# An eight-layer audio tower on one core: PSUM banks shared out to front and back layers, mixtures that weight hidden units, tree gates on ScalarE

## The chip, the core and the metric

The kernel runs on one core of a Trainium2 chip. The metric is device time in microseconds (us) for one execution, the median of several runs. Engines are named PE (TensorE, matrix products; PEld is its loading of weights), DVE (VectorE), ACT (ScalarE), POOL (GpSimd) and SP (SyncE, which here only issues transfers). PSUM has eight banks of 128 partitions by 512 float32.

## The reference

A stack of four attention layers and four feed-forward layers, with residual sums, over 32 sequences of 128 tokens and 64 features. What matters here, cut down:

```
# mixtures (layers 0 and 1): 8 experts, the best 2 per token
w_full = normalised weights of the best two experts, 0 for the others
for e in range(8):
    y = y + w_full[..., e, None] * (gelu(xn @ W1[e] + b1[e]) @ W2[e] + b2[e])
# attention of layer 2: 8 heads of 32
scores = einsum("bhid,bhjd->bhij", q, k) * 32 ** -0.5
out = einsum("bhij,bhid->bhjd", softmax(scores), v) * sigmoid(x @ W_gate.T + b_gate)
h = x + out @ W_final.T + b_final
# feed-forward of layer 2: a tree of depth 7, one path per token
for i in range(8):
    out = out + (x @ w2s[node_i] + b2s[node_i]) * gelu(|x . w1s[node_i] + b1s[node_i]|)
    # node_i+1 = 2 * node_i + 1 + (score of node_i > 0)
```

The fourth feed-forward layer looks up values by products of keys; it is the second phase below.

## The kernel before, in words

A first part loads and splits weights: `load_weights` brings the tree's weights in pieces through five staging buffers and makes of each a high and a low half-precision part. Then a loop runs over 8 groups of 4 sequences (512 tokens). In each group one block holds all eight layers in turn: tokens, `layer0_attention`, `mixture` for layer 0, `layer1_attention`, `mixture` for layer 1, `layer2_attention`, `layer2_tree`, `layer3_attention`. Every engine has its own program, written out layer behind layer by `group`; semaphores carry each hand-over, and an engine does its program strictly in order. The residual `h` goes from layer to layer on VectorE, so the first operation of a layer (the moments of a normalisation, `L248`) needs the last sum of the layer before. When all groups are through, a second phase (`first_front`, `some_units`) does the lookup of layer 3; it takes from about 2204 us to the end and the change leaves its code alone.

The places that matter:

- `mixture`: hidden units are pairs of half-precision products (`L431`), in banks 2 and 3 by turns; ScalarE's gelu (`L470`) frees each; the expert outputs (`L450`, float32) go to four banks 4 to 7, two of them for each half of the experts; VectorE multiplies a bank of outputs by the expert weights (`L507`) and sums over experts (`L510`), four times, with sums into `h` (`L513`, `L514`, `L516`).
- `layer2_attention`: all score products (`L629`) of 8 turns (2 pairs of sequences by 4 strips of 32 rows) go to the eight banks; VectorE takes each bank's maximum (`L690`, `L691`), ScalarE the exponentials (`L665`), VectorE scales values by the reciprocal sums (`L695`, `L700`), PE mixes (`L640`) for a whole pair, with the four strips of 32 columns one after another in the innermost loop; then gate (`L705`) and output product (`L646`).
- `layer2_tree`: VectorE grows paths (`L1033`, `L1036`), PE multiplies them by node weights (`L876`) level by level, then in quarters for the last two levels; gates of a level are spread over partitions by PE (`L870`), copied by ScalarE (`L1000`), multiplied with the level's products by VectorE (`L1047`), and PE folds the result into one bank (`L898`).

A product of float32 stands as two records in a trace.

Of the kernel before, what the change touches and what calls it, by code (L numbers as in the profile page):

```python
# [23 lines left out]
ALU = mybir.AluOpType  # L24
# [17 lines left out]
QUARTERS = 4  # L42
# [28 lines left out]
def pack_columns():  # L71
# [7 lines left out]
        "m0_router": (FB, EXPERTS), "m0_b1": (128, EXPERTS // 2), "m0_w2": (128, EXPERTS * F),  # L79
        "m0_b2": (EXPERTS, F),  # L80
# [3 lines left out]
        "m1_b2": (EXPERTS, F),  # L84
# [11 lines left out]
def lay_out(inp):  # L96
# [18 lines left out]
    w2 = np.zeros((2, F, EXPERTS // 2, 2, F), f)  # L115
    for e in range(EXPERTS):
        w2[e % 2, :, e // 2, e % 2, :] = inp["L0_ffn_w2"][e]
    d["m0_w2"] = w2.reshape(128, EXPERTS * F)
    d["m0_b2"] = inp["L0_ffn_b2"]
# [5 lines left out]
    d["m1_b2"] = inp["L1_ffn_b2"]  # L125
# [107 lines left out]

class Norm:


    def __init__(self, m, name, src, dst, turned, bank=0, eps=LN_EPS, split=False):
        self.m, self.src, self.dst, self.turned, self.bank, self.eps = m, src, dst, turned, bank, eps
# [6 lines left out]
    def dve_normalize(self, v, link):  # L245
        m = self.m
        for b in range(GS):
            last = v.bn_stats(m.stats[:, b, :], self.src[:, b, :])  # L248
        link(last)
        for b in range(GS):  # L250
            last = v.bn_aggr(m.moments[:, b, :], m.stats[:, b, :])
        link(last)
        v.tensor_scalar(m.var[:], m.moments[:, :, 1], self.eps, None, ALU.add).then_inc(self.var, 1)  # L253
        v.wait_ge(self.std, 1)
        link(v.reciprocal(m.rstd[:], m.std[:]))
        for b in range(GS):
            last = v.tensor_scalar(self.dst[:, b, :], self.src[:, b, :], m.moments[:, b, 0:1],  # L257
                                   m.rstd[:, b:b + 1], ALU.subtract, ALU.mult)
        return last

    def act_root(self, a):
        a.wait_ge(self.var, 1)
        a.activation(self.m.std[:], self.m.var[:], ACT.Sqrt).then_inc(self.std, 1)  # L263
# [16 lines left out]
    def act_high(self, a):  # L280
        a.wait_ge(self.inps, 1)
        a.copy(self.m.split, self.m.ps[:, self.bank, :]).then_inc(self.high, 1)

    def dve_low(self, v):

        v.wait_ge(self.high, 1)
        low = self.m.split[F:128, :]
# [7 lines left out]

def layer0_tokens(nc, m, g):

    parts, sums, var, std, own = (m.sem("tok_" + x) for x in (
        "partial_moments", "moments_in_psum", "var", "std", "dve"))
    def vector(v):  # L300
        link = chain_of(v, own)
        v.wait_ge(m.window_loaded, 16)
        v.sem_clear(m.window_loaded)
        link(v.tensor_tensor(m.window[:], m.window[:], spread(m.w["tok_w"], 1, GS), ALU.mult))
        link(v.tensor_reduce(m.n[:], m.window[:].rearrange("p b (k f) -> p b f k", k=TAPS), AX.X, ALU.add))
        link(v.tensor_tensor(m.n[:], m.n[:], spread(m.w["tok_b"], 1, GS), ALU.add))
        for b in range(GS):
            last = v.bn_stats(m.stats[:, b, :], m.n[:, b, :])
        link(last)
        for b in range(GS):  # L310
            last = v.bn_aggr(m.moments[:, b, :], m.stats[:, b, :])
        link(last)

        link(v.tensor_copy(m.small[:, 0:GS], m.moments[:, :, 0]))
        link(v.tensor_tensor(m.small[:, GS:2 * GS], m.small[:, 0:GS], m.small[:, 0:GS], ALU.mult))
        v.tensor_tensor(m.small[:, GS:2 * GS], m.small[:, GS:2 * GS], m.moments[:, :, 1], ALU.add).then_inc(parts, 1)  # L316
# [3 lines left out]
        link(v.tensor_tensor(m.var[:], m.small[:, GS:2 * GS], m.small[:, 2 * GS:3 * GS], ALU.subtract))  # L320
        v.tensor_scalar(m.var[:], m.var[:], TOK_EPS, None, ALU.add).then_inc(var, 1)
        v.wait_ge(std, 1)
        link(v.reciprocal(m.rstd[:], m.std[:]))
        for b in range(GS):
            last = v.tensor_scalar(m.n[:, b, :], m.n[:, b, :], m.small[:, b:b + 1], m.rstd[:, b:b + 1],
                                   ALU.subtract, ALU.mult)
        link(last)
        link(v.tensor_tensor(m.n[:], m.n[:], spread(m.w["tok_gamma"], 1, GS), ALU.mult))
        link(v.tensor_tensor(m.n[:], m.n[:], spread(m.w["tok_beta"], 1, GS), ALU.add))
        link(v.scalar_tensor_tensor(m.n2[:], m.n[:], 0.0, spread(m.w["tok_alpha"], 1, GS), ALU.min, ALU.mult))  # L330
        link(v.scalar_tensor_tensor(m.h[:], m.n[:], 0.0, m.n2[:], ALU.max, ALU.add))

    def tensor(pe):
        pe.wait_ge(parts, 1)
        pe.matmul(m.ps[:, 0, 0:2 * GS], m.w["mean128"], m.small[:, 0:2 * GS], start=True, stop=True).then_inc(sums, 1)  # L335

    def scalar(a):
        a.wait_ge(var, 1)
        a.activation(m.std[:], m.var[:], ACT.Sqrt).then_inc(std, 1)
# [4 lines left out]
def layer0_attention(nc, m, g):  # L344

    norm = Norm(m, "l0a", m.h, m.n, m.nT)
    proj, copied, ucopied, scored, masked, mixed, mixed_sb, out, own = (m.sem("l0a_" + x) for x in (
        "projected", "a_and_b_copied", "u_copied", "scores", "scores_masked", "mixed", "mixed_copied", "out", "dve"))
    aT, bT = m.big[0:F, 0, :], m.big[0:F, 1, :]
    un, sT, mixT = m.big[:, 2, 0:GS * F], m.big[:, 3, :], m.big[0:F, 4, :]  # L350
    def tensor(pe):
        norm.pe_turn(pe)
        pe.wait_ge(norm.ready, 1)
        pe.matmul(m.ps[0:F, 1, :], m.w["wa"], m.nT[0:F, :], start=True, stop=True).then_inc(proj, 1)
        pe.matmul(m.ps[0:F, 2, :], m.w["wb"], m.nT[0:F, :], start=True, stop=True).then_inc(proj, 1)
        for b in range(GS):
            last = pe.matmul(m.ps[:, 3, b * F:(b + 1) * F], m.nT[:, b * T:(b + 1) * T], m.w["wu"], start=True, stop=True)
        last.then_inc(proj, 1)
        pe.wait_ge(copied, 2)
        for b in range(GS):  # L360
            at = slice(b * T, (b + 1) * T)
            last = pe.matmul(m.ps[:, 4, at], bT[:, at], aT[:, at], start=True, stop=True)
# [1624 lines left out]
```

## Time and profile before

| what | us |
|---|---|
| median of 3 runs | 4941.05 (4937.02 to 4946.09) |
| profiled execution | 4936.01 |
| its span in the trace | 4934.2 |
| first operation of the first group | 63.9 |
| from group to group | 267.7 |
| tokens, layer 0 attention, layer 0 mixture | 10.74, 18.00, 23.53 |
| layer 1 attention, layer 1 mixture | 15.84, 31.14 |
| layer 2 attention, tree, layer 3 attention | 39.63, 97.71, 27.15 |
| end of the group | 4.92 |
| busy PE, DVE, ACT over the span | 83%, 68%, 43% |

The stretches are those of the first group; each begins with the first VectorE operation of the layer. The shares of the last line are over both phases; the second, some 2630 us, is dense and hides how sparse the first is, so the first is read by stretches. PEclk in a view is the granted TensorE clock as a share of 2.4 GHz.

### The profile page before, as it was taken

The page shows a single profiled execution, that of the slowest core. Times are in us where ns is not written, and L with a number is a line of the kernel's source. Part 1 is how long each engine was busy: PE and PEld are TensorE (multiplying, and loading weights), DVE is VectorE, ACT ScalarE, POOL GpSimd, SP SyncE. Part 2 cuts the span into 40 slices and gives each one's busy share as a digit, 9 for nine tenths or more (in the row PEclk, how much of TensorE's full clock was granted, in tenths as well). Part 3 has the DMA queues.
Part 4 walks back from the last instruction along what each step waited for, and adds up shares of the span by engine and source line. Part 5 has one row for each costly group of instructions (what it writes and reads, how often), then busy time and mean ns, then how long its engine had stood idle before and what let it go on. Part 6 is the DMA issues. An engine that isn't in the chain of part 4 may idle for free. (4 is left out here: it accounts for less than half of the span.)

```text
span 4934.2 us, 54674 instructions
## 1 busy us (share of the span) xinstructions
PE 4079.1 (83%) x18432; PEld 2274.9 (46%) x18432; DVE 3349.6 (68%) x8896; ACT 2127.4 (43%) x3446; POOL 128.0 (3%) x268
## 2 busy tenths in 40 slices
PE   2675768575757667574999999999999999999998
PEld 1444444344434444442555544555545555455554
DVE  4555646464646555465777777777777777777786
ACT  2314131222223131412555555555555555555555
POOL 0000000000000000000000000000000000000000
PEclk9675858576767768586999999999999999999999
DMA  4000000000000000000000000000000000000000
GB/s 105 1 6 1 6 0 6 1 5 2 1 6 1 6 1 6 1 8 22 21 4 21 4 5 21 4 4 21 4 22 4 4 21 4 5 21 4 21 4 12
DMA packets 23348, 52.00 MB, mean 11 GB/s; under 512 B 10880, under 2 KB 19328, under 8 KB 20608
## 3 DMA queue, kind: packets, MB, share of 16 engines
q1 hardware_dynamic: 22640, 45.47, 3.0%
q8 instruction: 168, 2.75, 0.2%
q10 hardware_dynamic: 400, 2.62, 0.2%
q14 instruction: 140, 1.15, 0.1%
HBM read 47.04 MB, written 1.05 MB: 10 GB/s over the span
## 5 line engine op out<-in xcount | busy, mean ns | idle before, releaser
L1351 PE MATMUL ps<-wts,table 128*128 128x512 f32 x4096 | 1930.1, 594 | 0.0
L1470 DVE SCALAR_TENSOR_TENSOR wts<-ps,exps 128x1024 f32<-128x1024 f32 x1024 | 1253.8, 1224 | 543.6 <-issue 176.1
L1425 ACT ACTIVATE exps<-ps,shift 128x1024 f32<-128x1024 f32 x1024 | 1140.2, 1114 | 1085.2 <-PE ps L1337 1085.2
L1351 PEld LDWEIGHTS ps<-wts,table 128*128 128x128 f32 x4096 | 781.2, 191 | 643.6 <-issue 496.8
L1337 PE MATMUL ps<-mixes,sel 128*128 128x512 f16 x2048 | 616.0, 383 | 26.6 <-issue 13.9
L876 PE MATMUL ps<-path,tree_w 128*128 128x512 f16 x2040 | 483.2, 390 | 17.6 <-DVE path L1033 16.8
L1337 PEld LDWEIGHTS ps<-mixes,sel 128*128 128x128 f16 x2048 | 185.8, 100 | 354.4 <-issue 312.3
L1036 DVE TENSOR_TENSOR path<-path,turn 128x2048 f16<-128x2048 f16 (+2 forms) x264 | 301.5, 1180 | 46.5 <-DVE path L1036 25.8
L263 ACT ACTIVATE std<-var 128x4 f32<-128x4 f32 x80 | 16.4, 205 | 709.9 <-DVE var L253 709.9
L876 PEld LDWEIGHTS ps<-path,tree_w 128*128 128x128 f16 x2040 | 201.4, 102 | 242.9 <-DVE path L1033 19.8
L276 PE MATMUL ps<-packed,n 128*64 128x128 f32 x640 | 77.5, 421 | 163.9 <-DVE n L257 104.7
L268 PE MATMUL ps<-packed,n 128*64 128x128 f32 x128 | 34.0, 421 | 186.0 <-DVE n L257 186.0
L1033 DVE TENSOR_TENSOR path<-path 128x2048 f16<-128x2048 f16 (+2 forms) x136 | 149.8, 1141 | 14.1 <-PE ps L876 13.8
L1447 POOL COPY x<-input_all 128x512 f16<-128x512 f16 x66 | 40.3, 611 | 4274.0 <-POOLq L1958 2271.2
L276 PEld LDWEIGHTS ps<-packed,n 128*64 128x64 f32 x640 | 61.5, 219 | 183.0 <-DVE n L257 110.2
L1410 ACT COPY mixes<-ps 128x1024 f16<-128x1024 f16 x130 | 130.5, 1004 | 4.0 <-PE ps L1313 4.0
L450 PEld LDWEIGHTS ps<-packed,big 128*128 128x128 f32 x768 | 121.8, 234 | 15.6 <-issue 8.8
L335 PE MATMUL ps<-small,packed 128*128 128x8 f32 x16 | 4.8, 372 | 149.9 <-DVE small L316 149.9
L507 DVE TENSOR_TENSOR tree<-ps,gate 128x512 f32<-128x512 f32 x64 | 44.2, 691 | 119.2 <-PE ps L450 117.8
L450 PE MATMUL ps<-packed,big 128*128 128x64 f32 (+1 forms) x768 | 118.0, 313 | 0.0
L1000 ACT COPY big<-ps 128x512 f32<-128x512 f32 x64 | 37.5, 586 | 174.8 <-PE ps L870 174.8
L1313 PEld LDWEIGHTS ps<-ident,split 128*128 128x128 f16 x1040 | 69.6, 99 | 85.0 <-issue 73.0
(254 smaller groups left out, 5193.1 us busy)
## 6 DMA issues: line engine op xcount, KB each, us to landing
table<-table_dram SPq DMA_DIRECT2D x9, 2048.0 KB, 7.7
front<-head_dram SPq DMA_DIRECT2D x66, 128.0 KB, 2.1
path<-win_dram SPq DMA_DIRECT2D x9, 640.0 KB, 3.9
path<-tree_w_dram SPq DMA_DIRECT2D x11, 512.0 KB, 14.9
path<-tree_w_dram ACTq DMA_DIRECT2D x5, 512.0 KB, 21.9
path<-wide_dram SPq DMA_DIRECT2D x1, 1920.0 KB, 11.5
packed<-pack_dram SPq DMA_DIRECT2D x1, 1902.0 KB, 21.8
wo<-head_dram SPq DMA_DIRECT2D x64, 16.0 KB, 2.0
```

The costliest lines, as they stand in the source:

```text
L276: last = pe.matmul(self.m.ps[half * F:(half + 1) * F, self.bank, b * T:(b + 1) * T], self.dst[:, b, :], self.m.w["ident"], start=True, sto ...
L450: last = pe.matmul(m.ps[:, 4 + 2 * half + b // 2, (b % 2) * 4 * F + at:(b % 2) * 4 * F + at + wide], act[:, u, b * T:(b + 1) * T], w2[:, u ...
L507: link(v.tensor_tensor(weighted.rearrange("p (b e f) -> p b e f", b=2, e=4), m.ps[:, 4 + i, :].rearrange("p (b e f) -> p b e f", b=2, e=4) ...
L876: ins = pe.matmul(m.ps[:, bank[d], :], m.tree_w[:, place, :], m.path[:, path, :], start=first, stop=last)
L1033: ins = v.tensor_tensor(m.path[:, out, :], m.path[:, parents, :], m.path[:, rights, :], ALU.subtract)
L1036: ins = v.tensor_tensor(m.path[:, out, :], m.path[:, parents, :], spread(m.turn[:, turn, :], 1, n), ALU.mult)
L1313: last = pe.transpose(out[:, (i * GS + b) * T:(i * GS + b + 1) * T], m.split16[:, 2 * pair + i, b, :], m.ident16[:])
L1337: ins = pe.matmul(m.ps[:, c % 4, :], m.sel[:, e * 128:(e + 1) * 128], m.mixes[:, u % 2, c // SELECTORS, :], start=True, stop=True)
L1351: pe.matmul(m.ps[:, 4 + u % 2, :], m.table[:, table, c * 128:(c + 1) * 128], m.wts[:, (u * CHUNKS + c) % RING, :], start=c == 0, stop=c == ...
L1410: a.copy(m.mixes[:, q, 2 * pair:2 * pair + 2, :].rearrange("p i t -> p (i t)"), m.ps[:, 6, :].bitcast(F16)).then_inc(s["mixes"], 1)
L1425: a.activation(m.exps[:, at, :].rearrange("p k t -> p (k t)"), m.ps[:, at, :].rearrange("p k t -> p (k t)"), ACT.Exp, bias=m.shift[:, 0:1] ...
L1470: v.scalar_tensor_tensor(flat(m.wts[:, at, :]), flat(m.ps[:, sums, :]), 0.0, flat(m.exps[:, sums, :]), ALU.is_ge, ALU.mult).then_inc(s["we ...
```

## The change

Front layers (tokens to layer 2's attention) use banks 0 to 2 alone and buffers of their own (`room`, `front_stream`); the tree and layer 3's attention use banks 3 to 7 and `back_stream`. Each program is now a generator that yields due times, and `group` can merge a front list and a back list by these times. The call passes all eight layers as the first list and an empty second one, so that each layer still follows the one before it, also from group to group. In the mixtures one bank holds hidden units; the expert weights are turned, copied, spread over partitions by PE, and multiplied into the hidden units, so that all experts' outputs and biases add up in one bank. In layer 2's attention two banks hold scores, and mixing goes by turn. In the tree ScalarE copies products and scales the folded sums by the gates, and PE adds them by an identity product. Tree pieces are half the size when loaded (8 buffers), with the quarters of the last levels cut in two; the window of the next group is loaded in layer 2's attention instead of layer 3's.

```diff
-QUARTERS = 4
+QUARTERS = 8
...
 def mixture(nc, m, which):
...
+        def hidden_unit(u):
+            if u:
+                pe.wait_ge(acted, u)
...
             for part in range(2):
-                last = pe.matmul(m.ps[:, 2 + u % 2, :], w1[:, part, u * 128:(u + 1) * 128], m.split,
+                last = pe.matmul(m.ps[:, 0, :], w1[:, part, u * 128:(u + 1) * 128], s.split[:],
                                  start=part == 0, stop=part == 1)
...
+        def spread_unit(u):
+            if u:
+                pe.wait_ge(weighted, u)
+            pe.matmul(m.ps[:, 1, :], of_unit(u), m.weightsT[:], start=True, stop=True).then_inc(spreads, 1)
+
+        def add_unit(u):
+            pe.wait_ge(weighted, u + 1)
             for b in range(GS):
...
+                last = pe.matmul(m.ps[:, 2, b * F:(b + 1) * F], act[:, u, b * T:(b + 1) * T], w2[:, u * F:(u + 1) * F],
+                                 start=False, stop=u == units - 1 and b == GS - 1)
...
-            link(v.tensor_tensor(weighted.rearrange("p (b e f) -> p b e f", b=2, e=4),
...
-            link(v.tensor_reduce((m.n2, m.n)[half][:, seqs, :], weighted.rearrange("p (b e f) -> p b f e", b=2, e=4),
...
 def layer2_attention(nc, m, g):
...
+    score_bank = lambda i: 1 + i % 2
...
+            else:
+                pe.wait_ge(exped, 4 * (i - 1))
...
+        for i in range(turns + 2):
+            if i < turns:
+                yield score_at[i]
+                scores(i)
+            if i >= 2:
+                yield mix_at[i - 2]
+                mix(i - 2)
...
+        for i in range(turns + 2):
+            if i == 6:
+                yield mix_at[3] + 0.6
+                gate(0)
+            if i < turns:
+                yield score_at[i] + 0.8
+                maximum(i)
+            if i >= 2:
+                yield mix_at[i - 2] - 1
+                scale_values(i - 2)
...
-    buffers = 5
+    buffers = 8
...
 
-        def spread_gates(d):
-
...
+        def sums_of_levels():
+
+            for d in range(levels + 1):
+                if d < levels:
+                    yield done[d] + 1.5
+                    pe.wait_ge(level_copied, d + 1)
...
+                        last = pe.matmul(m.ps[:, 4, b * F:(b + 1) * F], m.product[:, d % 2, b * T:(b + 1) * T], m.halves[:],
+                                         start=True, stop=True)
...
+                    pe.matmul(m.ps[:, 3, 0:GS * F], m.w["ident"], m.gated[:, (d - 1) % 2].rearrange("p b f -> p (b f)"),
+                              start=False, stop=d == levels).then_inc(added, 1)
...
+                    for b in range(GS):
+                        last = a.activation(m.gated[:, (d - 1) % 2, b, :], m.ps[:, 4, b * F:(b + 1) * F], ACT.Copy,
+                                            scale=m.level_gate[:, d - 1, b:b + 1])
...
-            v.scalar_tensor_tensor(weighted[:, d % 2, :], m.ps[:, bank[d], :], 1.0 / (WSCALE * GSCALE), gates_of[:, d, :],
...
+        for _ in in_order(stream(back, STRETCH), stream(front, 1)):
+            pass
```

How rows stand on PE in layer 2's attention before, from the key and value products (`L609`, `L614`) to the output product:

```order
L609 MATMUL ps<-turn,wide_weights 128x512 x8
L614 MATMUL ps<-wide_weights,turn 128x256 x8
L629 MATMUL ps<-big 128x128 x32
L640 MATMUL ps<-path 32x128 x32
L646 MATMUL ps<-packed,big 128x64 x8
```

And after, where `L782` are scores and `L794` mixing:

```order
L742 MATMUL ps<-front_split,wide_weights 128x512 x8
L749 MATMUL ps<-wide_weights,front_split 128x256 x8
L782 MATMUL ps<-room 128x128 x12
L794 MATMUL ps<-room 32x128 x4
L782 MATMUL ps<-room 128x128 x4
L794 MATMUL ps<-room 32x128 x4
L782 MATMUL ps<-room 128x128 x4
...
L794 MATMUL ps<-room 32x128 x12
L809 MATMUL ps<-packed,room 128x64 x8
```

Scores of one turn and mixing of an earlier one now alternate. On VectorE, in the same layer after, a maximum (`L877`, `L878`) and a scaling of values (`L885`, `L888`) take turns:

```order
L877 TENSOR_REDUCE l2max<-ps 128x4
L878 TENSOR_SCALAR l2max<-l2max 128x4
L885 RECIPROCAL small<-l2sum 128x4
L888 TENSOR_TENSOR room<-room,small 128x4x32
L877 TENSOR_REDUCE l2max<-ps 128x4
L878 TENSOR_SCALAR l2max<-l2max 128x4
```

Before, all eight maxima stood ahead of the first scaling. On PE in layer 1's mixture before, hidden pairs (`L431`) and outputs (`L450`):

```order
L431 MATMUL ps<-turn,wide_weights 128x512 x6
L450 MATMUL ps<-packed,big 128x64 x4
L431 MATMUL ps<-turn,wide_weights 128x512 x2
L450 MATMUL ps<-packed,big 128x64 x4
L431 MATMUL ps<-turn,wide_weights 128x512 x2
L445 MATMUL ps<-packed,gate 8x128 x4
```

And after, with the transposes (`L518`), spreads (`L500`), bias products (`L532`) and adds (`L505`):

```order
L493 MATMUL ps<-front_split,wide_weights 128x512 x8
L518 MATMUL ps<-ident,weights 16x128 x4
L493 MATMUL ps<-front_split,wide_weights 128x512 x2
L500 MATMUL ps<-weightsT,twice 128x512
L532 MATMUL ps<-b_1,weightsT 128x64 x8
L493 MATMUL ps<-front_split,wide_weights 128x512 x2
L500 MATMUL ps<-weightsT,twice 128x512
L505 MATMUL ps<-packed,room 128x64 x4
```

Four hidden units stand ahead of the first transposes, and the first add stands behind six. On PE in the tree before, from level 2 on:

```order
L876 MATMUL ps<-path,tree_w 128x512 x4
L870 MATMUL ps<-ident,gate 128x128 x8
L962 MATMUL ps<-packed,tree 128x64 x8
L876 MATMUL ps<-path,tree_w 128x512 x24
L898 MATMUL ps<-halves,tree 128x64 x4
```

And after, with folds (`L1148`) and adds (`L1154`):

```order
L1081 MATMUL ps<-path,tree_w 128x512 x4
L1194 MATMUL ps<-packed,path 128x64 x8
L1148 MATMUL ps<-halves,product 128x64 x8
L1154 MATMUL ps<-gated,packed 128x256
L1081 MATMUL ps<-path,tree_w 128x512 x8
L1148 MATMUL ps<-halves,product 128x64 x4
L1154 MATMUL ps<-gated,packed 128x256
```

Two folds and an add now stand ahead of level 3.

## Rows read from the trace of the kernel before

**Rows 1.** The operations of one line: `L304`, first of a group.

```profile
L304 DVE TENSOR_TENSOR path<-path,packed x8: 1491/1493/1493, 63.9 to 1937.7; 128x1280 f32<-128x1280 f32 x8
```

**Rows 2.** Stretches by layer, first group; columns as in the first line.

```profile
core 0: us, PE busy (x) PEld busy (x) DVE busy (x) ACT busy (x) POOL busy (x), PEclk, DMA share, GB/s
...
92.63:116.16 23.53, 13.86 (x76) 10.87 (x76) 13.19 (x38) 8.56 (x12) 0.00 (x0) 0.97 0.00 1
116.16:132.00 15.84, 8.59 (x26) 5.11 (x26) 4.21 (x21) 6.02 (x14) 0.00 (x0) 0.50 0.00 1
132.00:163.14 31.14, 19.50 (x116) 15.58 (x116) 15.95 (x54) 11.40 (x17) 0.00 (x0) 0.66 0.00 1
163.14:202.77 39.63, 24.36 (x184) 16.84 (x184) 20.00 (x62) 17.38 (x72) 0.00 (x0) 0.59 0.00 0
202.77:300.48 97.71, 82.88 (x451) 46.89 (x451) 73.03 (x110) 16.03 (x25) 0.00 (x0) 0.86 0.00 1
```

**Rows 3.** Timeline of both mixtures: start, us, engine, line, operation, [idle before, releaser].

```profile
103.09 1.03 PE L431 MATMUL ps<-turn,wide_weights 128*128 128x512 f16 x2 [1.46 <-ACT big L470]
...
146.10 1.03 PE L431 MATMUL ps<-turn,wide_weights 128*128 128x512 f16 x2 [1.46 <-ACT big L470]
...
146.93 1.81 PE L450 MATMUL ps<-packed,big 128*128 128x64 f32 x8
147.17 0.69 ACT L470 ACTIVATE big<-ps,packed 128x512 f32<-128x512 f32 x1 [0.55 <-PE ps L431]
...
152.41 1.00 PE L450 MATMUL ps<-packed,big 128*128 128x64 f32 x8
...
154.34 0.69 DVE L507 TENSOR_TENSOR tree<-ps,gate 128x512 f32<-128x512 f32 x1 [9.34 <-PE ps L450]
...
155.06 1.05 DVE L510 TENSOR_REDUCE n<-tree 128x128 f32<-128x512 f32 x1
```

**Rows 4.** Timeline of layer 1's and layer 2's attention.

```profile
129.02 1.97 PE L553 MATMUL ps<-n,big 128*128 128x64 f32 x8 [0.68 <-ACT big L567]
...
179.79 5.00 PE L629 MATMUL ps<-big 32*128 32x128 f32 x64
...
181.68 0.69 DVE L690 TENSOR_REDUCE l2max<-ps 128x4 f32<-128x512 f32 x1
182.40 0.17 DVE L691 TENSOR_SCALAR l2max<-l2max 128x4 f32<-128x4 f32 x1
...
188.69 0.76 DVE L700 TENSOR_TENSOR path<-path,small 128x256 f32<-128x256 f32 x2
...
189.60 1.93 PE L640 MATMUL ps<-path 128*32 128x128 f32 x32 [4.81 <-DVE path L700]
...
198.60 3.68 PE L646 MATMUL ps<-packed,big 128*128 128x64 f32 x16 [1.47 <-DVE big L705]
202.31 0.42 DVE L707 TENSOR_TENSOR h<-h,ps 128x256 f32<-128x256 f32 x1 [3.77 <-PE ps L646]
```

**Rows 5.** Stretches around layer 2's scores in the second group, columns as above.

```profile
449.00:452.00 3.00, 3.00 (x44) 3.00 (x43) 2.86 (x7) 2.18 (x13) 0.00 (x0) 1.00 0.02 5
...
455.00:459.00 4.00, 1.93 (x32) 1.51 (x32) 1.33 (x5) 4.00 (x26) 0.00 (x0) 0.50 0.00 0
```

**Rows 6.** Timeline of the tree, and one line's ScalarE operations of 128x64.

```profile
227.91 1.95 PE L962 MATMUL ps<-packed,tree 128*128 128x64 f32 x16
...
239.37 1.10 PE L898 MATMUL ps<-halves,tree 128*128 128x64 f32 x8 [2.50 <-DVE tree L1047]
...
244.62 0.69 DVE L1047 SCALAR_TENSOR_TENSOR tree<-ps,big 128x512 f32<-128x512 f32 x1 [0.17 <-issue]
...
244.84 0.61 PE L870 MATMUL ps<-ident,gate 128*128 128x128 f16 x8
...
L1404 ACT ACTIVATE e<-v x65: 256/256/257, 2287.5 to 4885.8; 128x64 f32<-128x64 f32 x65
```

**Rows 7.** Timeline of loading, one full-size piece of the second half.

```profile
41.32 1.22 DVE L774 TENSOR_TENSOR path<-path 128x1024 f32<-128x1024 f32 x1
42.57 1.91 ACT L756 ACTIVATE tree_w<-path 128x2048 f16<-128x2048 f32 x1 [3.49 <-DVE path L774]
44.52 2.29 DVE L776 SCALAR_TENSOR_TENSOR tree_w<-path,tree_w 128x2048 f16<-128x2048 f32 x1 [1.98 <-ACT tree_w L756]
```

More of the change, by code:

```diff
@@ new lines, in project_values @@
+        def project_values(half, bank):
+            for b in (2 * half, 2 * half + 1):
+                for part in range(2):
+                    last = pe.matmul(m.ps[:, bank, (b % 2) * 256:(b % 2 + 1) * 256], s.split[:, b * T:(b + 1) * T],
+                                     m.wide16["a2_wv"][:, part, :], start=part == 0, stop=part == 1)
+            last.then_inc(proj, 1)
+        yield 16
+        pe.wait_ge(gated, 1)
+        pe.wait_ge(norm2.low, 1)
+        project("a2_wq", 0, 1)
+        project("a2_wq", 1, 2)
@@ new lines, in mix @@
+        def mix(i):
+            pair, r = divmod(i, 4)
+            pe.wait_ge(vready, i + 1)
+            if i == 4:
+                pe.wait_ge(ogated, 1)
+            for b in range(2):
+                for k in range(2):
+                    col = (4 * k + r) * D2
+                    last = pe.matmul(m.ps[32 * r:32 * r + 32, 0, (2 * k + b) * T:(2 * k + b + 1) * T],
+                                     values[:, 2 * pair + b, col:col + D2], pr[:, r, b, k, :], start=True, stop=True)
+            last.then_inc(mixed, 1)
@@ L832, in layer2_tree @@
     sides = 2 ** (TREE_DEPTH - 2)
+    chunks_of_last = [x for x in steps if x[0] == "last"]
+    due, at = {}, 25.5
+    for step in steps:
+        due[step] = at if step[1] else 20.5
+        at += 0.3 * step[3] if step[1] else 0
+    grown = at
+    done = [17.5, 24.5] + [2.5 + max(due[x] for x in steps if x[1] == d - 1 and x[0] == "left") + 0.1 * 2 ** d for d in range(2, 6)]
+    done += [grown + 1.5, grown + 2.5]
+    turns_at = [16 + 1.2 * d for d in range(TREE_DEPTH)]
     def places(kind, level, at, n):
@@ L948, in tensor @@
+        yield from level(1)
+        yield 25
         pe.wait_ge(gated, 1)
@@ L1210, in _, with in_order, group, steps @@
             v.wait_ge(norm.low, 1)
-def group(nc, programs):
+LAST = 1000
+FRONT = ((0, layer0_tokens), (13.5, layer0_attention), (32, layer0_mixture), (57, layer1_attention), (76, layer1_mixture),
+         (113, layer2_attention))
+BACK = ((LAST, layer2_tree), (LAST, layer3_attention))
+STRETCH = 1.2
+def in_order(*streams):
+    waiting = []
+    for i, steps in enumerate(streams):
+        for due in steps:
+            waiting.append([due, i, steps])
+            break
+    while waiting:
+        waiting.sort(key=lambda x: x[:2])
+        yield waiting[0][0]
+        for due in waiting[0][2]:
+            waiting[0][0] = max(due, waiting[0][0])
+            break
+        else:
+            waiting.pop(0)
+def group(nc, front, back):
+    def steps(eng, part):
+        def stream(layers, stretch):
+            for start, layer in layers:
+                for due in part(layer)(eng):
+                    yield due if due == LAST else (start + due) * stretch
+        for _ in in_order(stream(back, STRETCH), stream(front, 1)):
+            pass
     with nc.Block() as block:
@@ L1863, in audio_tower @@
             sems_of = phase
+            m.front_stream = Stream(phase, nc, "front")
             m.n2 = sb(phase, "n2", [128, GS, F])
```

942 lines of the change are left out of this document (549 added, 393 removed).

## The prediction

> **What bounds the kernel now.** Read the marker of a group first [rows 1]: the first VectorE operation of a group comes eight times from 63.9 to 1937.7 us, so a group takes (1937.7 - 63.9) / 7 = 267.7 us and eight take some 2140. The second phase behind them is the same code in both kernels, and loading lies ahead; the change is priced in a group, then times eight, plus loading. Then the table of stretches by layer [rows 2]: in no front layer is an engine busy for its whole stretch. Layer 1's mixture has TensorE busy 19.50 of 31.14 us, VectorE 15.95; layer 2's attention 24.36 and 20.00 of 39.63. These layers are chains of hand-overs, and a change is worth what it does to the hand-over that comes last. Only the tree (82.88 of 97.71) is close to TensorE's own work. The column PEclk matters as much: 0.50 in layer 1's attention, 0.66 and 0.59 in the two layers behind it, where 0.50 is the lower level, 1.2 of 2.4 GHz.
>
> **What the change does not do.** Both lists of layers go into one list and the other is empty, so each engine's order still has one layer behind the other; no work of a next group is put beside the tree. Fewer banks and narrower hand-overs are then all that the front layers get. The tokens, both first attentions and layer 3's attention keep their chains: 0.
>
> **Mixture of layer 1: +9.1 us a group.** Before, two hidden banks let PE run a hidden pair (1.03) beside the gelu (0.69) of the pair before, then adds by four sequences (8 records, 1.81) [rows 3]; the last part is VectorE's four products (0.69) and four sums (1.05) behind PE. After, bank 0 alone holds hidden units: pair and gelu take turns, 1.03 + 0.69 + 0.05 = 1.77. The first gelu is done as before, since the second pair starts on it at 146.10 [rows 3]; the fourth then ends at 151.4. Then come transposes of the weights on PE, a copy of them on ScalarE (0.6, bounded by the 0.69 of a gelu of as many columns; to 151.95), and on PE hidden 4, spread 0, eight b2 products (about 0.1 each: an eighth of the 512 columns of half a pair, and its hand-over), hidden 5, spread 1: to 155.3. VectorE's product of a unit (0.69) lies beside the next PE work. From there on PE sets the pace: an add is 8 records, 1.55 to 1.81 at the low clock (1.55 taken, since neighbouring adds pipeline as the 8 records of the faster stretch do), a spread is half a pair, 0.43, and a hidden pair 0.85 without its fill. Add 0 ends at 156.9; two units with hidden, spread and add 2.83 each, to 162.5; four of spread and add 1.98 each, to 170.4; the last add 1.55 and VectorE's closing sum 0.42: 172.3, against 163.14 [rows 2], +9.1. The saved 4 x (0.69 + 1.05) = 7.0 us of VectorE is off the path, since the same sum is now PE's. The clock decides this term. Before, it rose at 152.1: the eight records of an add took 1.81 until then and 1.00 from 152.41 on [rows 3]. Ahead of that rise lay pairs of 512 columns and adds without a gap. After, gelus stand between the pairs until 151.4, and later the 512-column work thins to one spread for each add. I take the low clock. With the high one from 152 on, the same list is 12 us and ends at 164.5 (+1.4), with the rise at 157 at 166.7 (+3.6).
>
> **Mixture of layer 0: +2.9.** Same code, four units, all hidden ahead. The second pair starts at 103.09 [rows 3]; pair, gelu three times 1.77 give 108.5 for the last gelu, the copy 109.1, spread 0.43, VectorE 0.69, then spread and add for four units at 1.98 less the overlap of the first, the closing sum 0.42: 119.0 against 116.16 [rows 2]. Ends -0.3 (adds at 1.00) and +3.7 (at 1.81).
>
> **Layer 2's attention: +19.8, the largest term.** Before, all 64 score records go in one stretch of 5.00 us into eight banks, exps follow back to back, and the mixing of a pair of sequences, with the four column strips taking turns record by record, takes 1.93 for 32 records [rows 4]. After, two banks hold scores: eight turns, and on PE scores of turn i+1 stand behind mixing of turn i-2, while on VectorE the scaling of values for turn i-2 stands behind the maximum of turn i. So every turn is a closed ring: scores i, maximum i (0.69 + 0.17, 0.89 with its hand-over), reciprocal and value scaling of i-2, mixing i-2, scores i+1. The exps fit beside it: ScalarE is busy 17.38 us in the whole layer [rows 2], at most 2.2 a turn. Who is queued behind: PE with the next scores, and ScalarE, which waits for their maximum. Prices: reciprocal and scaling are a small operation like the 0.17 behind the maximum and a part of the 0.76 of two larger scalings, 0.43 to 0.50 with the hand-over; scores are 8 records on one row strip, mixing 8 records on one column strip, neither shown alone. Nearest: 8 records of 1.97 in layer 1's attention, and 1.93 / 32 = 0.06 a record when four strips take turns, where each strip alone then has one in 0.24 [rows 4]. I take 1.97 and 1.75. The turn: 1.97 + 0.05 + 0.89 + 0.45 + 0.05 + 1.75 = 5.15. Scores 2 start at about 183.2, scores 7 five turns later at 208.95, their maximum and exps end at 213.35 (1.97, 0.89 and 1.5), mixings 6 and 7 at 217.6, the gate 218.4, the closing product 3.68 (unchanged, [rows 4]) at 222.1, its sum (0.42) 222.6. The layer ended at 202.77 [rows 2]: +19.8. At the high clock the records halve, the turn is 3.3, five of them are 9.25 less, tail and closing product 5 less: +5.4. The clock, by [rows 5]: in the second group q, k and v ran back to back, clock 1.00, and the 32-row scores filled 449 to 452; right behind, it is 0.50 in 455 to 459, through mixings. So scores and mixings did not hold it there, and here they come thinner. Low taken; ends +5.4 and +22 (1.97 for mixing too, turn 5.4).
>
> First the row, then the rule: 32 mixing records in 1.93 us though the same 8 on one strip would need about as long [rows 4]. The Trainium skill, TensorEngine Tiling (Array Packing), section Key Properties, says that tiles work independently, loads and products in parallel, which the row agrees with. The page adds that a change of the tiling mode drains the engine; here scores (32 rows) and mixing (32 columns) change 14 times a group. No row prices a drain; estimate by a record's 0.2 us: 14 x 0.2 x 8 = 22 us more.
>
> **The tree: +2.5.** VectorE loses eight gate products (0.69 each) and PE eight spreads of gates (0.61 each) [rows 6]; VectorE has no level gates to wait for and level 2 comes some 2 us earlier. But folds now stand on PE ahead of level 3, with a trip to ScalarE between them: 16 b2 records (1.95 at the high clock, 3.4 low), fold 0 (1.10 to 1.7), ScalarE's four scalings (4 x 0.256 = 1.0), fold 1, an add of 256 columns (0.85). These 8.65 us put level 3 some 5 us later. Level 5 gives back 6 x 0.61 + 0.5 = 4.2. The quarters so start 0.8 later; two gate products less beside them give 1.5 back; behind the last leaf copy, fold, scalings, add and sum take 5.5 where product, fold and sum took 2.3: 0.8 - 1.5 + 3.2 = 2.5. Ends -0.6 (tail 1 shorter, level 3 hidden behind paths) and +8 (nothing given back in level 5).
>
> **Loading: +5 once.** Pieces are half the size. VectorE's product, ScalarE's cast and VectorE's difference still take turns in the second half [rows 7]: eight of (1.22 + 1.91 + 2.29) / 2 + 0.3 = 3.0 make 24 against 4 x 5.42 = 21.7; the window is loaded ahead of them (2 to 3 us). Ends 0 and 9. The window's transfer in a group, moved from layer 3's to layer 2's program on SP, stands behind nothing else there and has the tree to land in: 0.
>
> **The sum.** 2.9 + 9.1 + 19.8 + 2.5 = 34.3 a group, times eight 274, plus 5: 279. The profiled execution took 4936.0 (span 4934.2); 5215. The median of the runs is 5 above it, so 5220.
>
> **The rivals.**
> (B) The clock rises in layer 1's mixture after all. For: hidden, spread and add are without a gap from 152.4 on. Against: thinner work than before. Then +1.4 to +3.6 there, 6.3 less: 5220 - 8 x 6.3 = 5170.
> (C) Layer 2's ring runs at the high clock. For: PE busy for 3.7 of 5.15 us; against [rows 5]. 5220 - 8 x 14.4 = 5105; with B 5055.
> (D) The tree's hand-overs before level 3 are not given back (+8), or strips drain: 5220 + 8 x 5.5 = 5264, with the 22 us 5286.
> (E) The other side, faster: VectorE's removed work set the end. It loses 7.0 + 7.0 in mixtures and 5.5 in the tree, and adds 12 products of 0.69, 8.3: 11.2 a group, 90 in all; with loading 4941 + 5 - 90 = 4856. It holds if VectorE's queue in mixtures and tree is what ends each layer even with PE's added work. For: the products and sums do end both mixtures [rows 3]. Against: VectorE is busy for half of those stretches [rows 2] and the adds need PE records that did not get fewer. It decides once a unit on PE costs less than the 1.74 that VectorE spent for a bank.
> (F) The orders overlap front and back: tree and layer 3 (97.7 + 27.2) beside a front for seven groups, 870 less, 4070. The orders of all engines speak against it.
>
> **How the numbers follow.** Forecast 62 in 100, B 15, C 10, B with C 3, D 6, E 2, F 1, and 1 for about no change. The range reaches from C's 5105 with 10 to spare to D's worst, 5286: 5095 to 5290. It leaves out B with C, E and F, some 7 in 100, and what I have not thought of. A measurement of this kernel tells about 0.2% from no change. Slower by more: 62 + 15 + 10 + 3 + 6 = 96; faster 3; within 1.
>
> **What would show it.** Layer 2's attention near 59 us with PEclk 0.5 and score starts 5 us apart; a turn of 3.3 is C. Layer 1's mixture near 40 us and adds of 1.5; adds of 1.0 are B. The tree near 100, level 3 later and the quarters at the old pace. A marker every 302 us. Wrong if a front layer that kept its chain grows, or if the second phase, priced at nothing, does.

## The result, and the profile after

| | before | after |
|---|---|---|
| median, us (4 runs each) | 4940.39 (4937.02 to 4946.09) | 5221.34 (5216.95 to 5229.25) |
| ratio after / before | | 1.0569 (1.0551 to 1.0588) |
| span of the profiled execution | 4934.2 | 5214.9 |
| first operation of the first group | 63.9 | 61.6 |
| from group to group | 267.7 | 303.5 |

The forecast was 5220 with a range of 5095 to 5290. Its sum is close partly because two misses cancel, as the terms show. The marker of a group first, which answers to [rows 1] (operations of one line; durations least/median/most in ns, first and last start):

```profile
L325 DVE TENSOR_TENSOR room<-room,packed x8: 1492/1493/1494, 61.6 to 2185.8; 128x1280 f32<-128x1280 f32 x8
```

(2185.8 - 61.6) / 7 = 303.5 us a group. Each layer from its first VectorE operation to the next layer's, mean of the eight groups (last row: of the seven that another group follows), us:

| layer | before | after | difference | forecast (ends) |
|---|---|---|---|---|
| layer 0 attention | 18.01 | 17.93 | -0.1 | 0 |
| layer 0 mixture | 23.53 | 27.31 | +3.8 | +2.9 (-0.3 to +3.7) |
| layer 1 attention | 15.84 | 15.84 | 0 | 0 |
| layer 1 mixture | 30.57 | 43.45 | +12.9 | +9.1 (+1.4 at the high clock) |
| layer 2 attention | 39.50 | 57.39 | +17.9 | +19.8 (+5.4 to +22) |
| tree | 97.99 | 98.71 | +0.7 | +2.5 (-0.6 to +8) |
| layer 3 attention, end of group, tokens | 42.33 | 42.54 | +0.2 | 0 |
| sum | 267.8 | 303.2 | +35.4 | +34.3 |

Eight times 35.4 is 283; loading gave 2.3 back, and 281 is the difference of the spans. Stretches of the second group after, which answer to [rows 2] (us, busy time of PE, PEld, DVE, ACT, POOL, PEclk, share and rate of transfers):

```profile
392.22:419.53 27.31, 18.45 (x80) 12.06 (x80) 8.59 (x35) 8.55 (x12) 0.00 (x0) 0.50 0.00 1
419.53:435.37 15.84, 8.59 (x26) 5.11 (x26) 4.21 (x21) 6.02 (x14) 0.00 (x0) 0.50 0.00 0
435.37:478.82 43.45, 31.75 (x124) 20.09 (x124) 14.07 (x54) 11.50 (x17) 0.00 (x0) 0.50 0.00 1
478.82:536.98 58.16, 41.22 (x184) 28.69 (x184) 22.17 (x73) 18.18 (x73) 0.00 (x0) 0.56 0.04 12
536.98:635.19 98.21, 84.19 (x403) 45.35 (x403) 68.21 (x99) 22.92 (x57) 0.00 (x0) 0.86 0.00 1
```

PE's busy time in layer 1's mixture rises from 19.50 to 31.75 though it has only 8 records more: the whole mixture now runs at 0.50, the lower level, where it had 0.66 on average. VectorE does less there, 14.07 for 15.95, and that buys nothing. The 0.97 of layer 0's mixture in [rows 2] must not be set against the 0.50 here: that trace has no record of the clock before 107.7 us, and in its second group the same mixture, 23.54 us long, stands at 0.65.

Layer 1's mixture, timeline of the second group (start, us, engine, line, operation, [idle before, releaser]), which answers to [rows 3]:

```profile
453.10 1.03 PE L493 MATMUL ps<-front_split,wide_weights 128*128 128x512 f16 x2 [0.78 <-ACT room L561]
...
458.34 1.97 PE L505 MATMUL ps<-packed,room 128*128 128x64 f32 x8
...
460.10 1.06 PE L493 MATMUL ps<-front_split,wide_weights 128*128 128x512 f16 x2
461.10 0.60 PE L500 MATMUL ps<-weightsT,twice 16*128 16x512 f16 x1
461.63 1.97 PE L505 MATMUL ps<-packed,room 128*128 128x64 f32 x8
461.74 0.69 DVE L611 TENSOR_TENSOR room<-room,ps 128x512 f32<-128x512 f32 x1 [2.60 <-PE ps L500]
...
467.35 1.97 PE L505 MATMUL ps<-packed,room 128*128 128x64 f32 x8
...
469.25 0.60 PE L500 MATMUL ps<-weightsT,twice 16*128 16x512 f16 x1
469.78 1.97 PE L505 MATMUL ps<-packed,room 128*128 128x64 f32 x8
```

Read starts against starts: add at 458.34, hidden pair at 460.10, spread at 461.10, next add at 461.63. So a unit is 1.76 + 1.00 + 0.53 = 3.29 us on PE without a gap, and 2.43 without a hidden pair (467.35 to 469.78). VectorE sits idle for 2.60 of the 3.29, waiting for PE. Ahead of the first add, the third and the fourth hidden pair each wait 0.78 for the gelu of the pair before, as the first line shows.

Layer 2's attention after, from the second group, which answers to [rows 4]:

```profile
505.01 2.07 PE L782 MATMUL ps<-room 32*128 32x128 f32 x8
507.19 0.69 DVE L877 TENSOR_REDUCE l2max<-ps 128x4 f32<-128x512 f32 x1 [4.08 <-PE ps L782]
507.91 0.17 DVE L878 TENSOR_SCALAR l2max<-l2max 128x4 f32<-128x4 f32 x1
507.99 0.17 DVE L885 RECIPROCAL small<-l2sum 128x4 f32<-128x4 f32 x1
508.19 0.29 DVE L888 TENSOR_TENSOR room<-room,small 128x128 f32<-128x128 f32 x1
508.54 1.92 PE L794 MATMUL ps<-room 128*32 128x128 f32 x8 [1.46 <-DVE room L888]
510.39 2.07 PE L782 MATMUL ps<-room 32*128 32x128 f32 x8
...
526.46 2.07 PE L782 MATMUL ps<-room 32*128 32x128 f32 x8
...
529.99 3.65 PE L794 MATMUL ps<-room 128*32 128x128 f32 x24 [1.46 <-DVE room L888]
...
534.49 2.00 PE L809 MATMUL ps<-packed,room 128*128 128x64 f32 x16 [0.85 <-DVE room L894]
```

This is the ring: scores, maximum, scaling, mixing, next scores, 510.39 - 505.01 = 5.38 us. Each side waits for the other once a turn: VectorE 4.08 for scores, PE 1.46 for the scaling.

### The profile page after: what moved, and what is told of

Its sections match the earlier page's. It is cut to its first block and busy times, and to the rows that moved or that the text cites. A ratio compares the mean times of both kernels' runs of the same rounds, so it can differ in the third digit from the quotient of the medians.

```text
span 5214.9 us, 54617 instructions
## 1 busy us (share of the span) xinstructions
PE 4358.7 (84%) x18144; PEld 2406.5 (46%) x18144; DVE 3279.4 (63%) x8891; ACT 2189.7 (42%) x3718; POOL 128.1 (2%) x268
## 5 line engine op out<-in xcount | busy, mean ns | idle before, releaser
L1235 ACT ACTIVATE product<-ps 128x512 f32<-128x512 f32 x64 | 37.5, 601 | 466.5 <-PE ps L1081 466.5
L611 DVE TENSOR_TENSOR room<-room,ps 128x512 f32<-128x512 f32 x96 | 66.0, 687 | 260.1 <-PE ps L500 260.1
L505 PEld LDWEIGHTS ps<-packed,room 128*128 128x128 f32 x768 | 169.7, 328 | 35.0 <-issue 35.0
L505 PE MATMUL ps<-packed,room 128*128 128x64 f32 x768 | 184.8, 427 | 0.0
L838 ACT ACTIVATE room<-ps,l2max 128x128 f32<-128x128 f32 x256 | 90.3, 367 | 203.3 <-DVE l2max L878 203.3
L794 PE MATMUL ps<-room 128*32 128x128 f32 x512 | 105.0, 419 | 69.2 <-DVE room L888 69.2
L493 PE MATMUL ps<-front_split,wide_weights 128*128 128x512 f16 x192 | 99.3, 621 | 64.0 <-ACT room L561 64.0
L1728 POOL COPY x<-input_all 128x512 f16<-128x512 f16 x66 | 40.3, 610 | 4555.7 <-POOLq L2241 2550.8
L877 DVE TENSOR_REDUCE l2max<-ps 128x4 f32<-128x512 f32 x64 | 44.2, 691 | 165.1 <-PE ps L782 165.0
L280 ACT ACTIVATE front_std<-front_var 128x4 f32<-128x4 f32 x56 | 11.5, 205 | 305.7 <-DVE front_var L267 305.7
```

The costliest lines, as they stand in the source:

```text
L493: last = pe.matmul(m.ps[:, 0, :], w1[:, part, u * 128:(u + 1) * 128], s.split[:], start=part == 0, stop=part == 1)
L505: last = pe.matmul(m.ps[:, 2, b * F:(b + 1) * F], act[:, u, b * T:(b + 1) * T], w2[:, u * F:(u + 1) * F], start=False, stop=u == units - 1 ...
L794: last = pe.matmul(m.ps[32 * r:32 * r + 32, 0, (2 * k + b) * T:(2 * k + b + 1) * T], values[:, 2 * pair + b, col:col + D2], pr[:, r, b, k, ...
L838: a.activation(pr[:, r, b, k, :], m.ps[:, score_bank(i), c * T:(c + 1) * T], ACT.Exp, bias=m.l2max[:, pair, 4 * r + c:4 * r + c + 1], scal ...
```

## The experiments

All are edits of the changed kernel; the kernel before was timed beside each. What is given as a gain is against 5221.

**Scores ahead of mixing.** The ring is opened by one index.

```diff
-        for i in range(turns + 2):
+        for i in range(turns + 3):
             if i < turns:
                 yield score_at[i]
                 scores(i)
-            if i >= 2:
-                yield mix_at[i - 2]
-                mix(i - 2)
+            if i >= 3:
+                yield mix_at[i - 3]
+                mix(i - 3)
```

> The changed kernel, but in layer 2's attention PE does the scores of turn i+1 ahead of the mixing of turn i-2 (mixing one turn later), nothing else. Theory: a turn is 5.38 us because scores, maximum, scaling and mixing stand in one closed ring; with mixing out of the ring PE's own two pieces of 2.07 and 1.91 us set a turn of about 4.0, six turns lose 1.4 each, the layer goes from 57.4 to about 49, the kernel from 5221 to 5150 to 5165. Rival 1, the two score banks set the turn (scores wait for exps): then no more than 1 us a group, 5213 to 5221. Rival 2, a drain at each switch between 32-row and 32-column products is most of the records' price: the switches stay, so also 5213 to 5221.

Measured: 5129.72, 92 less; ratio to before 1.0379 (1.0362 to 1.0397). Layer 2's attention fell from 57.39 to 46.70 us, more than expected. Its timeline, second group:

```profile
494.97 2.07 PE L782 MATMUL ps<-room 32*128 32x128 f32 x8
496.98 1.92 PE L794 MATMUL ps<-room 128*32 128x128 f32 x8
497.15 0.69 DVE L877 TENSOR_REDUCE l2max<-ps 128x4 f32<-128x512 f32 x1 [2.62 <-PE ps L782]
...
498.82 2.07 PE L782 MATMUL ps<-room 32*128 32x128 f32 x8
500.82 1.92 PE L794 MATMUL ps<-room 128*32 128x128 f32 x8
```

PE goes from one to the other without a wait and a turn is 3.85 us. Same records, same banks, same switches: 1.53 us of each turn was the order alone. Both rivals fall as the main cause. The layer still takes 7.2 us more than before the change (39.50), and the experiments do not say how much of that is the two score banks.

**Mixing by pair of sequences.** Four turns are mixed together, the strips innermost, as before the change.

```diff
-        for i in range(turns + 2):
-            if i < turns:
-                yield score_at[i]
-                scores(i)
-            if i >= 2:
-                yield mix_at[i - 2]
-                mix(i - 2)
+        for i in range(turns):
+            if i == 6:
+                yield mix_at[3]
+                mix(0)
+            yield score_at[i]
+            scores(i)
+        yield mix_at[7]
+        mix(1)
...
+            for b in range(2):
+                for k in range(2):
+                    for r in range(4):
...
```

> The changed kernel, but in layer 2's attention the mixing of four turns goes together, four column strips by turns record by record as in the kernel before, behind scores 5 and behind scores 7; still two score banks and three banks in all. Theory: the eight mixings of 1.91 us shrink to two of 1.93 and leave the ring, the score banks alone cost a turn of about 2.3 (half of scores 2.07, maximum 0.9 and exps 1.45): the layer at 43 to 46 us, the kernel at 5110 to 5135, that is, most of the layer's loss is the order and not the banks. Rival, the two banks are the price: the layer stays above 53 us and the kernel above 5185.

Measured: 5145.50, 76 less. The layer is 47.33 us, 10.1 below the changed kernel, but not the 43 to 46 expected, and 7.8 above before. What is left shows on ScalarE:

```profile
206.82 1.93 PE L794 MATMUL ps<-room 128*32 128x128 f32 x32 [1.46 <-DVE room L889]
208.88 0.37 ACT L839 ACTIVATE room<-ps,l2max 128x128 f32<-128x128 f32 x1 [5.65 <-PE ps L794]
```

The exps of the second pair write the buffers that the mixing of the first reads, so ScalarE waits 5.65 us for it. That wait is of the buffers, not of the banks. And 1.8 us a group went to the tree, which took 102.3 us in five groups instead of 98.2: the clock rose 35 us into the tree there and not 20 us. The changed kernel has one such tree, 102.27 us, with the clock rising 34.6 us into it.

**Two banks for hidden units.**

```diff
-            if u:
-                pe.wait_ge(acted, u)
+            if u >= 2:
+                pe.wait_ge(acted, u - 1)
...
-                last = pe.matmul(m.ps[:, 0, :], w1[:, part, u * 128:(u + 1) * 128], s.split[:],
+                last = pe.matmul(m.ps[:, 3 * (u % 2), :], w1[:, part, u * 128:(u + 1) * 128], s.split[:],
...
```

> The changed kernel, but hidden units of both mixtures use two banks by turns (0 and 3; bank 3 is idle here, since no back layer runs beside). Theory: the first four units lose their wait for the gelu before, 3 times 0.75 = 2.2 us in each mixture, 4.4 us a group, 5186; the units behind keep their pace, as PE sets it, unless the denser start lets the clock rise as in the kernel before; then layer 1's mixture loses some 7 us more and layer 0's some 3, 5105. Rival, VectorE's product per unit sets the pace: under 1 us a group, above 5213.

Measured: 5161.60, 60 less: layer 0's mixture 24.53 (2.8 less), layer 1's 40.34 (3.1 less). That is the wait for the gelu, worth more than the 2.2 us a mixture that were expected, and the clock did not rise: it stayed at 0.50 through both mixtures. Why it is 0.6 to 0.9 more was not traced.

**Products that nothing reads.**

```diff
             hidden_unit(u)
+            for _ in range((5, 2, 2, 0)[u]):
+                pe.matmul(m.ps[:, 7, :], w1[:, 0, 0:128], s.split[:], start=True, stop=True)
```

> The changed kernel, plus nine products per mixture whose result nothing reads (f16, 128 by 512, into bank 7): five behind hidden pair 0, two behind pairs 1 and 2, where PE waits for ScalarE. Theory: the mixtures' pace is PE's at the lower clock level; if PE is kept busy while it waits, the clock rises, an add of 8 records falls from 1.64 to 1.0, layer 1's mixture from 43.4 to about 36 and layer 0's from 27.3 to about 25, 8 to 10 us a group: 5140 to 5160. Rival, the records' price is not the clock's (weight loading, hand-overs by VectorE): no gain, and up to 1 us a group lost where the products don't fit, 5221 to 5230.

Measured: 5119.15, 102 less, with nine more products in each mixture. Layer 1's mixture fell from 43.45 to 34.36, layer 0's from 27.31 to 24.65. Stretches and timeline of the first group, columns as above:

```profile
142.00:146.00 4.00, 3.82 (x10) 1.08 (x10) 1.98 (x13) 2.20 (x3) 0.00 (x0) 0.50 0.00 0
146.00:150.00 4.00, 3.39 (x13) 0.85 (x11) 0.00 (x0) 1.92 (x3) 0.00 (x0) 0.77 0.00 0
150.00:154.00 4.00, 3.57 (x25) 1.83 (x25) 1.38 (x2) 1.98 (x4) 0.00 (x0) 1.00 0.01 4
```

```profile
154.22 1.10 PE L505 MATMUL ps<-packed,room 128*128 128x64 f32 x8
...
155.17 0.59 PE L493 MATMUL ps<-front_split,wide_weights 128*128 128x512 f16 x2
155.69 0.38 PE L500 MATMUL ps<-weightsT,twice 16*128 16x512 f16 x1
...
156.01 1.10 PE L505 MATMUL ps<-packed,room 128*128 128x64 f32 x8
```

PE was kept at work from 142 on, the granted clock went from 0.50 to 1.00, and a unit takes 156.01 - 154.22 = 1.79 us for 3.29. In the whole mixture PE is busy 25.61 us for 31.75, with nine products more. The clock was the larger part of this layer's loss, 9.1 of 12.9 us. It stayed high through six of the eight adds; the last two, from 161.42 on, took 3.65 together, at 0.50 again. In layer 0's mixture it was high from 100.0 to 106.9, under the hidden pairs (0.60 for 1.03), and back at 0.50 for the adds, which from the second on took 1.97 there.

**Folds later in the tree.**

```diff
+    later = lambda d: 9 if d < 2 else 0
...
-                    yield done[d] + 1.5
+                    yield done[d] + 1.5 + later(d)
...
-                    yield done[d - 1] + 4.5
+                    yield done[d - 1] + 4.5 + later(d - 1)
```

> The changed kernel, but in the tree the folds, scalings and adds of levels 0 and 1 stand 9 units of due time later in PE's and ScalarE's order, so that level 3 follows level 2's bias products and one fold. Theory: level 3 waits some 6 us less and VectorE's idle time of 5.08 us before level 3's right halves goes; the later folds (3 times 0.5) are paid back at the high clock; the tree from 98.2 to 93 to 96, the kernel 20 to 40 us below 5221. Rival, level 5 and the quarters are bound by PE and a late level 3 is caught up there: the tree stays within 1 us, the kernel above 5213.

Measured: 5200.97, 20 less, at the edge of what was expected. VectorE's wait before level 3's right halves, in the changed kernel and here:

```profile
265.15 2.36 DVE L1284 TENSOR_TENSOR path<-path 128x2048 f16<-128x2048 f16 x2 [5.08 <-PE ps L1081]
```

```profile
262.35 2.36 DVE L1285 TENSOR_TENSOR path<-path 128x2048 f16<-128x2048 f16 x2 [0.68 <-PE ps L1082]
```

The wait went from 5.08 to 0.68, and seven trees fell from 98.2 to 95.2 us; an eighth took 102.7. So the tree gained two thirds of what the wait lost. The two are not quite the same thing: in these seven trees the clock also stays at 1.00 once it has risen 20 us into the tree, where in the changed kernel it falls back twice for 3.4 us, and the run does not part the clock's share from that of the wait.

**Three edits together, still in series.** Scores ahead, idle products, late folds.

> The changed kernel with three edits together, still one layer behind the other: scores ahead of mixing, the nine idle products in each mixture, late folds in the tree. Theory: the terms are independent; 5221 less 92 (scores ahead) less 102 (idle products) less 20 to 40: 4985 to 5010, above the 4941 of the kernel before, as two score banks and one hidden bank remain. Rival, they overlap (the same clock gained twice): above 5030.

Measured: 5025.62, ratio 1.0159 (1.0140 to 1.0177): 196 less of the 214 that the three gave alone, between theory and rival. One of eight mixtures of layer 1 stayed at 40.6 us, and six trees at 97.7 or more. Repaired, the layout still costs 1.6% when nothing runs beside; layer 2's attention takes 46.8 us there, 7.3 more than before the change, and layer 1's mixture, but for that one, 34.3 to 34.9, for 30.57.

**What a switch between the shapes costs.** The kernel with scores ahead, each turn's products issued twice.

```diff
             last.then_inc(scored, 1)
+            for b in range(2):
+                at = slice((2 * pair + b) * T, (2 * pair + b + 1) * T)
+                for k in range(2):
+                    pe.matmul(m.ps[:, (7, 6, 5, 3)[i % 4], (2 * b + k) * T:(2 * b + k + 1) * T],
+                              qT[rows, k, at], kT[rows, k, at], start=True, stop=True)
...
+                    last = pe.matmul(m.ps[32 * r:32 * r + 32, 4, (2 * k + b) * T:(2 * k + b + 1) * T],
+                                     values[:, 2 * pair + b, col:col + D2], pr[:, r, b, k, :], start=True, stop=True)
```

> The kernel with scores ahead of mixing, where each turn issues its four score products twice (the second four into banks 3, 5, 6 or 7, idle here and read by nothing) and its four mixing products twice (the second four into bank 4). It measures what 8 records cost behind 8 records of the same strip, against 8 records behind a switch: now 2.00 us from scores to mixing and 1.84 from mixing to scores, at the lower clock. If a switch between the two shapes drains the array at a price, 8 more records of the same strip cost clearly less than the stretch with the switch, 1.5 to 1.7 for scores and 1.7 for mixing; a turn of 3.85 becomes 7.1 to 7.25. If the price is the records' own on one strip, 1.9 to 2.0 and 1.8: a turn of 7.6 to 7.7. The layer grows by some 23 to 30 us a group either way.

One run, 5194.69, 65 above scores ahead. First group:

```profile
200.82 1.92 PE L799 MATMUL ps<-room 128*32 128x128 f32 x8
202.53 1.92 PE L804 MATMUL ps<-room 128*32 128x128 f32 x8
204.38 2.07 PE L782 MATMUL ps<-room 32*128 32x128 f32 x8
206.25 1.91 PE L788 MATMUL ps<-room 32*128 32x128 f32 x8
208.08 1.92 PE L799 MATMUL ps<-room 128*32 128x128 f32 x8
209.79 1.92 PE L804 MATMUL ps<-room 128*32 128x128 f32 x8
...
215.88 1.15 PE L782 MATMUL ps<-room 32*128 32x128 f32 x8
216.87 1.05 PE L788 MATMUL ps<-room 32*128 32x128 f32 x8
```

Eight mixing records behind mixing records of the same strip start 1.71 us apart (200.82 to 202.53), but 1.85 (202.53 to 204.38) when a switch follows: 0.14. Scores take 1.87 (204.38 to 206.25) when a switch lies ahead of them, 0.16 over the same 1.71; the second scores take 1.83 to the mixing, 0.12 over. So a turn's two switches cost 0.42 us, some 0.4 x 7 = 3 us a group, 24 in all. The Trainium skill, TensorEngine Tiling (Array Packing), section Key Properties, says that a change of mode drains the engine; the trace agrees, with 0.1 to 0.3 us a switch at the lower clock. The layer's time missed the expectation, since it grew by 4 to 8 us and not by 23 to 30: the clock rose within it. PE worked without a gap, the clock is 0.50 until 212, and then:

```profile
208.00:212.00 4.00, 4.00 (x18) 3.03 (x18) 0.00 (x0) 0.99 (x6) 0.00 (x0) 0.50 0.00 0
212.00:216.00 4.00, 4.00 (x33) 3.68 (x33) 1.23 (x4) 1.50 (x8) 0.00 (x0) 0.94 0.00 0
216.00:220.00 4.00, 4.00 (x34) 3.68 (x35) 0.10 (x1) 0.00 (x0) 0.00 (x0) 1.00 0.02 4
```

With scores ahead alone, each product issued once, PE was busy for all of 202 to 214 as well, and there the clock stayed at 0.50 until 220. Of the 65 us, 44 are in this layer; most of the rest is in the tree, which took 102.4 us or more in five groups here.

**Front beside back.** The layout as two lists: front of group g+1 merged with tree and layer 3's attention of group g.

```diff
-BACK = ((LAST, layer2_tree), (LAST, layer3_attention))
+BACK = ((0, layer2_tree), (100, layer3_attention))
...
-            with nc.Fori(0, groups) as g:
-                group(nc, layers(FRONT, g) + layers(BACK, g), [])
+            group(nc, layers(FRONT, 0), [])
+            nc.all_engine_barrier(sems_to_clear=used())
+            with nc.Fori(0, groups - 1) as g:
+                group(nc, layers(FRONT, g + 1), layers(BACK, g))
                 nc.all_engine_barrier(sems_to_clear=used())
+            group(nc, [], layers(BACK, groups - 1))
+            nc.all_engine_barrier(sems_to_clear=used())
```

> The changed kernel, but the front layers of group g+1 are given as the first list and the tree and layer 3's attention of group g as the second, with due times from 0 and 100 instead of the last place; the first front and the last back stand alone. Same arithmetic, banks and buffers. Theory: the 303 us of a group fall to what the longer of the two chains takes, the front's 177 us, up to 210 with engines in each other's way (PE's records of both are some 175 at the high clock, VectorE's 144): 7 times 177 to 210, plus 177 and 125, is 1540 to 1770 where 8 times 303 is 2424: 4340 to 4570, below the kernel before. Rival, PE's or VectorE's strict order makes the two lists wait for each other throughout: above 4800.

Measured: 4590.66 (4587.48 to 4596.00), ratio to before 0.9286 (0.9271 to 0.9302): 350 us below the kernel before and 631 below the changed one. It is 20 above the upper end expected. The marker:

```profile
L325 DVE TENSOR_TENSOR room<-room,packed x8: 1491/1492/1494, 62.3 to 1521.9; 128x1280 f32<-128x1280 f32 x8
```

(1521.9 - 62.3) / 7 is 208.5 us between fronts, the first of them alone. That one took 175.7 us, and the six merged ones 214.0 on average, for at most 210 expected, which accounts for the miss. The rival of strict orders that wait for each other throughout falls.

**Front beside back, scores ahead.** Both edits, and the first gate 1.4 units later.

> The kernel with front beside back, and in layer 2's attention scores of turn i+1 ahead of the mixing of turn i-2 (its first gate 1.4 units of due time later). Theory: layer 2's attention is partly beside layer 3's attention, whose records fill the ring's waits, so only a part of the 10.7 us a group is left to gain: 10 to 60 us below the kernel with front beside back alone. Rival, the ring is covered: within 10 us of it.

Measured: 4588.24, against 4590.66: no difference. The rival holds: the 92 us that the opened ring is worth in series are gone. The first front, which has nothing beside it, did become 10.2 us shorter (165.5 for 175.7), but the six merged intervals take 215.0 us and not 214.0. So the ring's loss is covered wherever another list runs beside it; which work covers it was not traced.

## Why the prediction was right, and where it was not

- **No overlap** (rival F): right. One layer follows another, and the second phase kept its time: from its first normalisation to the end 2726 us before and 2727 after (not the some 2630 given above).
- **Layer 2's ring**: right in mechanism, shown by the run with scores ahead. The turn was 5.38 for 5.15, scores being 2.18 to the maximum for 2.02 with the hand-over, and mixing 1.85 for 1.75. The term was 1.9 too large all the same: behind the last scores the layer took 10.5 us (526.46 to 536.98 in the second group) for 13.65. Closing products took 2.00 us for 3.68 [rows 4], since the clock had risen by then. The mixings of turns 5 to 7, with no scores between them, took 3.65 us for 24 records, still at the lower clock: records of two strips start side by side there, where the forecast let one mixing follow the other. Rival C, the high clock throughout, did not occur.
- **Layer 1's mixture**: right that PE at the lower clock sets the pace and that VectorE's saving is off the path; the run with idle products shows the clock's part, and rival B did not occur. The term was mis-sized: +12.9 for +9.1. The step that failed is "1.55 taken" for an add, with a spread of 0.43 and a hidden pair of 0.85. They measured 1.76 (1.90 with a spread behind it), 0.53 and 1.00, so a unit takes 3.29 for 2.83 with a hidden pair and 2.43 for 1.98 without. The layer was forecast at 172.3 - 132.0 = 40.3 us and took 43.45: two units of the one kind, four of the other and the last add make up these 3.1 us. The other 0.6 or so is the base: the forecast subtracts the first group's 31.14, and the mean before is 30.57. The 1.81 of [rows 3] stood there for just this work at just this clock; taking the smaller end had no row behind it. Layer 0's term, +3.8 for +2.9, missed in the same way and lies just above its upper end; besides, the terms that it lists add up to 118.6 at most and not to 119.0.
- **The tree**: the wait ahead of level 3 was seen (5.08 us), but its cost was oversized. Level 5's first product came 3.1 us later in the tree than before (41.3 for 38.2) and not 5. What follows came near the forecast: 4.9 given back up to the quarters for 4.2, 1.2 in the quarters for 1.5, and an end 3.2 longer, as worked out. So seven trees took 98.2 us, 0.2 more than before; the eighth, with the late clock, lifts the mean to +0.7 for +2.5.
- **Loading**: wrong in sign, -2.3 for +5. The eight pieces of the second half took 2.95 us each, as worked out (3.0). But the failed step had priced the first half at nothing, and it became shorter: the second half began at 36.60 us and not at 41.32 [rows 7]. Of these 4.7 us, 3.1 come from the first cast of a piece, which waits for its transfer and starts at 24.05 for 27.16; that the smaller size of the pieces brought it forward is likely, but not shown.

```profile
36.60 0.68 DVE L986 TENSOR_TENSOR path<-path 128x512 f32<-128x512 f32 x1
...
39.55 0.68 DVE L986 TENSOR_TENSOR path<-path 128x512 f32<-128x512 f32 x1
```

- **The sum**: +4.7 us a group too little in the mixtures, 3.7 too much in layer 2's attention and the tree, 7 too much in loading. Within the range on the strength of the mechanisms, to the last us by luck.
- **The other side** (rival E), that VectorE's removed work had set the end: no. After, VectorE waits for PE in each unit.

## What to carry to other kernels

Where two engines hand work back and forth, write down the ring, then look whether one place in an engine's order can take a piece out of it: one index was worth 92 us here. Price each record at the clock that its own stretch will have, by a row of that clock, and look at short waits of PE for what they do to the clock of what follows. A layout that shares banks for the sake of overlap costs time until the overlap is switched on; price both states.

## What the runs showed of the hardware

- Nine products per mixture that nothing reads, in PE's waits, made the kernel 102 us faster: the granted clock was at 1.00 through six of the eight adds of layer 1's mixture, where it was 0.50 without them. In layer 0's mixture it fell back to 0.50 as the adds began, so a clock once high does not hold through adds by itself.
- Products on one 32-wide strip alone do lift the clock: with each issued twice and no gap, it went from 0.50 to 1.00 at 212 us; with each issued once, and PE busy from 202 to 214 too, it rose at 220.
- When the clock rises decides more than the layer at hand: the same tree took 98.2 or 102.3 us, by whether the clock first rose 20 or 35 us into it.
- Products of different column strips with nothing between them ran side by side at the lower clock: 24 records of three strips in 3.65 us, where 8 of one strip take 1.92.
